# One PixArt block on one core: the guard's split, the attention's division and four layer norms change engine or order

## The chip, the cores and the metric

The kernel runs on one core of a Trainium2 chip. The metric is device time in microseconds (us) of one execution; the median of two runs of the kernel before is 238.78 us (238.42 to 239.13). Five engines work beside each other, each through its own queue in order: PE (matrix multiplies and transposes into PSUM), DVE (vector), ACT (activation functions), POOL, and SP, which here only issues DMAs. They meet only through semaphores.

## The reference, cut to what matters

Two layers over x of shape (8, 128, 128), with a condition vector and a context of the same shape. Layer zero is a norm, an attention over a prototype bank, a router with three experts and a gate. Layer one, which the change touches:

```python
x_norm = modulate(_ln(x), shift_a, scale_a)
q, k, v = split(x_norm @ W_qkv + b_qkv)                 # 16 heads of 8
attn = softmax(einsum("bhqd,bhkd->bhqk", q, k) * scale) # self attention
x = x + gate_a * ((attn @ v) @ W_proj + b_proj)
q_c = _ln(x) @ W_qc + b_qc                              # cross attention on _ln(context)
x = x + softmax(q_c k_c * scale) v_c @ W_cproj + b_cproj
x = x + gate_m * (gelu(modulate(_ln(x)) @ W_mlp1 + b_mlp1) @ W_mlp2 + b_mlp2)
# _ln(x) = (x - mean) * rsqrt(var + 1e-6), over the last axis
```

## The kernel before, in words

One program is written out step by step. A step such as ("scores", i, c) names what PE does, and ("scores_out", i, c) what DVE or ACT does with the result. START, ITEM with SIDE_WORK, and END are tables of steps (lines 58 to 130); `schedule` (line 133) joins them into one list, and every engine walks through that list and issues its own share. So the list sets the order in each queue, and an engine that waits at one step holds everything of its own that stands behind it.

The heart is a loop over 16 items: self attention of batch elements 0 to 7, then cross attention of the same eight. All 16 heads of an item are done in four groups of four heads (c = 0 to 3). The text calls the pass in which probabilities of item i are made "loop i". In it:

- PE makes the scores of item i+1, query rows by key columns (`scores_`, line 577). DVE reduces each group to its negated row maximum, the *guard* (line 911).
- DVE splits the 128x16 guard into a bf16 part and a bf16 rest (the step "guard", lines 920 and 921). PE transposes the pair (`guard_t_`, line 598) and DVE copies the result out of PSUM (line 928).
- PE makes the scores of item i again with keys in the rows (`probs1_`, line 604) and adds the transposed guard through matmuls. ACT takes the exponential twice, in float32 and float16 (lines 1103 and 1106), POOL their difference (line 1192).
- PE multiplies probabilities by values (`mix_`, line 623; values stand as three bf16 parts and a column of ones). DVE then takes the reciprocal of the sums (line 940), adds the three parts (line 941) and multiplies (line 944).

ITEM fixes this order in each queue: DVE has the four reductions of item i+1, the split, the division of item i-1 and the copy of the transposed guard; PE has the mix of item i-1 between the third and the fourth probs1 of item i, and the transpose of the guard at the end. SIDE_WORK puts the other steps of both layers (norms, projections, selections of heads, residual adds) between these.

A layer norm is: statistics on DVE (`stats`, lines 751 and 754), the inverse deviation on POOL (line 1157, and a power on line 1159), four tensor_scalar on DVE that write `hat` (line 765), four transposes on PE (line 374), and one to four ACT instructions that write `norm_t` (lines 1006 to 1015). NORMS (line 44) numbers them 0 to 10; 4 and 5 (kind "1") are those ahead of the self attention, 6 and 7 (kind "2") those ahead of the cross attention, for batch elements 0 to 3 and 4 to 7.

A PSUM bank is claimed by PE in rotation (`claim`, line 351), and PE first waits until the reader of its last contents has released it. While the loop runs, banks 6 and 7 serve all side work in turn.

Of the kernel before, what the change touches and what calls it, by code (L numbers as in the profile page):

```python
# [5 lines left out]
ALU = mybir.AluOpType  # L6
ACT = mybir.ActivationFunctionType
# [6 lines left out]
P = 128  # L14
# [22 lines left out]
for _name, _n in (("gamma", 1), ("beta", 1), ("e_b1", MH), ("gate_b1", 1), ("gate_b2", 1), ("out_b", 1), ("b_mod", 6),  # L37
# [8 lines left out]

HEADS = [("k", 0), ("q", 0), ("k", 1), ("q", 1), ("kc", 0), ("qc", 0), ("kc", 1), ("qc", 1)]
# [25 lines left out]
    ("hidden_out", 1, 1), ("hidden_out", 1, 2), ("hat_out", 4), ("delta_t_out", 0), ("proj", 1), ("hidden", 1, 4),  # L73
    ("sel", 0, 0), ("gate1_out", 1), ("stats", 4), ("sel", 0, 1), ("sel", 0, 2), ("sel", 0, 3), ("router", 1),
    ("norm", 4), ("sel", 1, 0), ("sel", 1, 1), ("proj_out", 0), ("sel", 1, 2), ("sel_out", 0, 0), ("sel", 1, 3),
# [89 lines left out]
def pixart_block(nc, x, ctx, ctx_turned, first, hidden_w, second, layer1, late, bias_rows, out):  # L165
    steps = schedule()

    with ExitStack() as stack:
# [41 lines left out]
        ident_h = sb("ident_h", [P, P], BF16)  # L210
# [17 lines left out]
        rstd = sb("rstd", [P, len(NORMS), HB])  # L228
        var_eps = sb("var_eps", [P, HB])
# [5 lines left out]
        guard = sb("guard", [P, 2, NH])  # L235
        guard_pair = sb("guard_pair", [P, 2, P], BF16)
        guard_t = sb("guard_t", [P, 2, P], BF16)
        rden = sb("rden", [P, NH])

# [29 lines left out]
        def part(at, n):  # L269
# [21 lines left out]
            "pool", "ident_made", "pair_sel_made", "diag_zero", "rstd_made", "rows_split", "values_low", "p_low",  # L291
# [44 lines left out]
        norm_turn = turns("stats")  # L336
        gated_out = [st for st in steps if st[0] == "mlp2_out" or st[0] == "attn_proj_out" and OUTS[st[1]][0] == 0]
# [8 lines left out]
        def _(pe):  # L346
# [30 lines left out]
            def hat_(n):  # L377
                k = norm_turn["stats", n]
                pe.wait_ge(S["hat_ready"], k)
                o = claim(("hat", n), "hat_t_ready", k, free())  # L380
                transposes(o, hat[:, k % 2], 0, NORMS[n][2]).then_inc(S["hat_t_made"], 1)
# [326 lines left out]
        def _(dve):  # L708
# [13 lines left out]
            dve.memset(guard_pair[:], 0.0)  # L722
            dve.memset(vals[:, :, :, :, 3 * D:VW].rearrange("p a b h o -> p (a b h o)"), 1.0)
            dve.wait_ge(S["ident_made"], 1)
            dve.tensor_copy(ident_h[:], ident[:])
# [117 lines left out]
            def expert_(b):  # L843
# [3 lines left out]
                if b == 0:  # L847
                    dve.wait_ge(S["hat_ready"], max(norm_turn["stats", 2], norm_turn["stats", 3]))
# [57 lines left out]
            def scores_(i, c):  # L906
                n = i * NC + c
                dve.wait_ge(S["scores_made"], n + 1)
                if i >= 2 and c == 0:
                    dve.wait_ge(S["guard_ready"], i - 1)  # L910
                dve.tensor_reduce(guard[:, i % 2, c * HC:(c + 1) * HC], by_batch(bank(("scores", i, c))), AX_X,  # L911
                                  ALU.max, negate=True).then_inc(S["scores_read"], 1)

            def guard_(i):
                dve.wait_ge(S["scores_read"], NC * (i + 1))
                if i == 0:
                    dve.wait_ge(S["vec_const"], 1)
                if i >= 2:
                    dve.wait_ge(S["guard_t_made"], i - 1)
                link(dve.tensor_copy(guard_pair[:, i % 2, 0:NH], guard[:, i % 2, :]))  # L920
                dve.tensor_tensor(guard_pair[:, i % 2, NH:2 * NH], guard[:, i % 2, :], guard_pair[:, i % 2, 0:NH],
                                  ALU.subtract).then_inc(S["guard_ready"], 1)

            def guard_t_(i):
                dve.wait_ge(S["guard_t_made"], i + 1)
                if i >= 2:
                    dve.wait_ge(S["scores_t_made"], NC * (i - 1))
                dve.tensor_copy(guard_t[:, i % 2, :], bank(("guard_t", i)).bitcast(BF16)[:, 0:P])\
                    .then_inc(S["guard_t_ready"], 1)

            def mix_(i):
# [8 lines left out]
                dve.reciprocal(rden[:], o[:, :, 3 * D])  # L940
# [361 lines left out]
```

## Time and profile before

| what | value |
|---|---|
| median of the runs | 238.78 us (238.42 to 239.13) |
| profiled execution, its own time | 240.96 us |
| its span in the trace | 239.2 us |
| PE busy | 197.7 us, 83% |
| DVE busy | 165.7 us, 69% |
| ACT busy | 137.4 us, 57% |
| POOL busy | 107.4 us, 45% |
| PE's granted clock, mean | 0.957 of full speed |

Busy shares are averages over stages with different limits. What decides is which engine's work ends last before another can go on; the busy time of an engine that had long been done costs nothing. An execution's time is a little longer than its span, here by 1.76 us.

### The profile page before, as it was taken

The page shows a single profiled execution, that of the slowest core. Times are in us where ns is not written, and L with a number is a line of the kernel's source. Part 1 is how long each engine was busy: PE and PEld are TensorE (multiplying, and loading weights), DVE is VectorE, ACT ScalarE, POOL GpSimd, SP SyncE. Part 2 cuts the span into 40 slices and gives each one's busy share as a digit, 9 for nine tenths or more (in the row PEclk, how much of TensorE's full clock was granted, in tenths as well). Part 3 has the DMA queues.
Part 4 walks back from the last instruction along what each step waited for, and adds up shares of the span by engine and source line. Part 5 has one row for each costly group of instructions (what it writes and reads, how often), then busy time and mean ns, then how long its engine had stood idle before and what let it go on. Part 6 is the DMA issues. An engine that isn't in the chain of part 4 may idle for free.

```text
span 239.2 us, 4248 instructions
## 1 busy us (share of the span) xinstructions
PE 197.7 (83%) x1457; PEld 127.2 (53%) x1457; DVE 165.7 (69%) x389; ACT 137.4 (57%) x290; POOL 107.4 (45%) x111
## 2 busy tenths in 40 slices
PE   1709999998999899639778879888969888869995
PEld 0306945594444596325345545555535556655583
DVE  6892488285423798984369895879897798973432
ACT  5004528914595537455447665787657777768551
POOL 1680048033200065571038671568564487876200
PEclk9976999999999999995999997999999999979999
DMA  6970000000001603100044302043421253100002
GB/s 205 401 297 0 0 4 0 1 0 3 0 0 44 157 22 88 47 0 3 3 112 107 89 15 53 22 92 89 90 54 34 62 118 90 44 4 0 0 3 88
DMA packets 7269, 14.59 MB, mean 61 GB/s; under 512 B 1488, under 2 KB 1872, under 8 KB 7120
## 3 DMA queue, kind: packets, MB, share of 16 engines
q1 hardware_dynamic: 7248, 14.32, 21.6%
q8 instruction: 12, 0.20, 0.4%
q14 instruction: 9, 0.07, 0.1%
HBM read 5.40 MB, written 0.52 MB: 25 GB/s over the span
## 4 chain that ended last, share of the span: by engine, by line
PE 48%; DVE 34%; issue 9%; DMA 4%; ACT 2%; SPq 1%; POOL 1%; DVEq 0%; ACTq 0%
DVE hat L765 8%; DVE guard L911 7%; PE banks L374 6%; PE banks L449 4%; PE banks L450 4%; PE banks L593 3%; PE banks L558 3%; PE banks L684 3%; PE banks L550 3%; PE banks L675 3%; DVE bn L751 3%; PE banks L614 2%; DMA res<-in_x_dram 2%; DVE guard_pair L920 2%; PE banks L514 2%
## 5 line engine op out<-in xcount | busy, mean ns | idle before, releaser
L1192 POOL TENSOR_TENSOR arena<-arena 128x512 f16<-128x512 f32 x64 | 73.3, 1167 | 39.2 <-ACT arena L1106 39.2
L1103 ACT ACTIVATE arena<-banks 128x512 f32<-128x512 f32 x64 | 38.7, 605 | 23.5 <-PE banks L617 23.5
L911 DVE TENSOR_REDUCE guard<-banks 128x4 f32<-128x512 f32 x64 | 41.2, 682 | 9.0 <-PE banks L593 8.6
L1106 ACT ACTIVATE arena<-banks 128x512 f16<-128x512 f32 x64 | 38.8, 606 | 0.0
L614 PE MATMUL banks<-diag,slots 128*128 128x512 f32 x64 | 30.1, 470 | 2.8 <-issue 1.9
L593 PE MATMUL banks<-diag,slots 128*128 128x512 f32 x64 | 28.8, 485 | 2.4 <-DVE res L870 0.8
L617 PE MATMUL banks<-guard_t,head_sel 128*128 128x128 bf16 x256 | 26.1, 226 | 0.0
L1184 POOL CAST vals<-vrest 128x512 bf16<-128x512 f32 x4 | 2.8, 706 | 44.6 <-DVE vrest L903 44.6
L617 PEld LDWEIGHTS banks<-guard_t,head_sel 128*128 128x128 bf16 x256 | 14.9, 100 | 14.2 <-issue 12.7
L765 DVE TENSOR_SCALAR hat<-res,moments,rstd 128x128 f32<-128x128 f32 x32 | 19.4, 868 | 3.5 <-POOL rstd L1159 3.5
L1092 ACT CAST slots<-banks 128x512 fp32r<-128x512 f32 x24 | 13.5, 592 | 12.9 <-PE banks L560 12.6
L1038 ACT ACTIVATE arena<-banks,abias 128x128 f32<-128x128 f32 x56 | 15.7, 376 | 5.1 <-PE banks L450 4.8
L558 PE MATMUL banks<-high,slot_sel 128*128 128x512 f32 x32 | 15.2, 475 | 4.1 <-DVE low L881 1.4
L374 PE MATMUL banks<-ident,hat 128*128 128x128 f32 x40 | 8.7, 353 | 11.7 <-DVE hat L765 11.7
L1157 POOL TENSOR_SCALAR var_eps<-moments 128x4 f32<-128x4 f32 (+1 forms) x11 | 2.6, 235 | 33.8 <-DVE moments L754 33.5
L614 PEld LDWEIGHTS banks<-diag,slots 128*128 128x128 f32 x64 | 12.6, 197 | 8.4 <-issue 4.6
L633 PE MATMUL banks<-vals,arena 128*128 128x25 bf16 x256 | 15.0, 174 | 0.3 <-issue 0.3
L633 PEld LDWEIGHTS banks<-vals,arena 128*128 128x128 f16 x256 | 14.2, 96 | 1.6 <-issue 1.6
L634 PE MATMUL banks<-vals,arena 128*128 128x25 bf16 x256 | 15.0, 174 | 0.0
L374 PEld LDWEIGHTS banks<-ident,hat 128*128 128x128 f32 x40 | 6.2, 183 | 15.9 <-DVE hat L765 14.7
L593 PEld LDWEIGHTS banks<-diag,slots 128*128 128x128 f32 x64 | 11.4, 193 | 5.4 <-issue 1.5
L634 PEld LDWEIGHTS banks<-vals,arena 128*128 128x128 f16 x256 | 13.8, 96 | 0.1
(146 smaller groups left out, 394.5 us busy)
## 6 DMA issues: line engine op xcount, KB each, us to landing
diag<-slots SPq DMA_DIRECT2D x48, 128.0 KB, 2.4
diag<-slots SPq DMA_DIRECT2D x32, 64.0 KB, 2.0
hidden_sb<-in_hidden_w_dram SPq DMA_DIRECT2D x1, 1348.5 KB, 8.3
layer_sb<-in_layer_dram SPq DMA_DIRECT2D x1, 768.0 KB, 10.6
late_sb<-in_late_dram SPq DMA_DIRECT2D x1, 640.0 KB, 12.0
res<-in_x_dram SPq DMA_DIRECT2D x2, 256.0 KB, 4.1
arena<-in_ctx_turned_dram SPq DMA_DIRECT2D x1, 512.0 KB, 5.4
ctx_tok<-in_ctx_dram SPq DMA_DIRECT2D x1, 512.0 KB, 9.1
```

What stands on the lines that cost most here:

```text
L374: last = pe.transpose(o[:, j * P:(j + 1) * P], src[:, b0 + j, :], ident[:, :])
L558: pe.matmul(o, slot_sel[:, k, c].rearrange("p j s d -> p (j s d)"), high[:, n % 2, :], start=True, stop=False)
L593: pe.matmul(o, slots_q[:, b, c, :], diag[:, (i - 1) % NR, 1, :, c, :], start=True, stop=True).then_inc(S["scores_made"], 1)
L614: pe.matmul(o, slots_k[:, b, c, :], diag[:, i % NR, 0, :, c, :], start=True, stop=False)
L617: last = pe.matmul(o[:, j * P:(j + 1) * P], head_sel[:, c * HC + j, :], guard_t[:, i % 2, :], start=False, stop=(j == HC - 1))
L633: pe.matmul(at, ph[:, i % 2, c, j * P:(j + 1) * P], vals[:, a, b, h, :], start=True, stop=False)
L634: last = pe.matmul(at, pl[:, i % 2, c, j * P:(j + 1) * P], vals[:, a, b, h, :], start=False, stop=True)
L765: last = dve.tensor_scalar(hat[:, k % 2, j, :], t[:, b0 + j, :], moments[:, n, j, 0:1], rstd[:, n, j:j + 1], ALU.subtract, ALU.mult)
L911: dve.tensor_reduce(guard[:, i % 2, c * HC:(c + 1) * HC], by_batch(bank(("scores", i, c))), AX_X, ALU.max, negate=True).then_inc(S["scores ...
L1103: act.activation(pf[:, n % PR, :], bank(("probs1", i, c)), ACT.Exp, scale=SCALE1)
L1106: act.activation(ph[:, i % 2, c, :], bank(("probs1", i, c)), ACT.Exp, scale=SCALE1)\
L1192: pool.tensor_tensor(pl[:, i % 2, c, :], pf[:, n % PR, :], ph[:, i % 2, c, :], ALU.subtract)\
```

## The change

Three parts.

- The guard is no longer split before the transpose. PE transposes the float32 guard (a 128x128 tile of which 16 columns are used), waiting only for the four reductions. DVE then splits it on its way out of PSUM: a cast of 16 rows to bf16, and a subtraction that writes the rest to rows 32 to 47.
- The division comes ahead of the sum of the three parts: reciprocal, a multiplication of 128x384 from PSUM into SBUF (which releases the bank), and then a sum from SBUF.
- Norms 4 to 7 are applied by ACT, as scale times x plus shift. POOL makes the shift with two more small instructions after the power. In the diff below, the last two pieces are ACT's norm and POOL's shift. The step ("norm", 4) is put before ("hat_out", 4) in START; the other three stay where they were in the list, but stand in another queue.

```diff
-            def guard_(i):
-                dve.wait_ge(S["scores_read"], NC * (i + 1))
...
-                link(dve.tensor_copy(guard_pair[:, i % 2, 0:NH], guard[:, i % 2, :]))
-                dve.tensor_tensor(guard_pair[:, i % 2, NH:2 * NH], guard[:, i % 2, :], guard_pair[:, i % 2, 0:NH],
-                                  ALU.subtract).then_inc(S["guard_ready"], 1)
             def guard_t_(i):
                 dve.wait_ge(S["guard_t_made"], i + 1)
...
-                dve.tensor_copy(guard_t[:, i % 2, :], bank(("guard_t", i)).bitcast(BF16)[:, 0:P])\
-                    .then_inc(S["guard_t_ready"], 1)
+                o = bank(("guard_t", i))[0:NH, 0:P]
+                high, low = guard_t[0:NH, i % 2, :], guard_t[2 * NH:3 * NH, i % 2, :]
+                link(dve.tensor_copy(high, o))
+                dve.tensor_tensor(low, o, high, ALU.subtract).then_inc(S["guard_t_ready"], 1)
...
-                dve.reciprocal(rden[:], o[:, :, 3 * D])
-                dve.tensor_reduce(t, o[:, :, 0:3 * D].rearrange("p h (s d) -> p h d s", s=3), AX_X, ALU.add)\
-                    .then_inc(S["mix_read"], 1)
+                link(dve.reciprocal(rden[:], o[:, :, 3 * D]))
+                scaled = thirds.rearrange("p (h x) -> p h x", h=NH)
+                dve.tensor_tensor(scaled, o[:, :, 0:3 * D], rden[:, :].unsqueeze(2).to_broadcast([P, NH, 3 * D]),
+                                  ALU.mult).then_inc(S["mix_read"], 1)
                 dve.wait_ge(S["mix_read"], i + 1)
-                dve.tensor_tensor(t, t, rden[:, :].unsqueeze(2).to_broadcast([P, NH, D]), ALU.mult)\
-                    .then_inc(S["attn_ready"], 1)
+                dve.tensor_reduce(t, scaled.rearrange("p h (s d) -> p h d s", s=3), AX_X, ALU.add)                    .then_inc(S["attn_ready"], 1)
...
             def guard_t_(i):
-                pe.wait_ge(S["guard_ready"], i + 1)
+                pe.wait_ge(S["scores_read"], NC * (i + 1))
                 o = claim(("guard_t", i), "guard_t_ready", i + 1, free())
-                pe.transpose(o.bitcast(BF16)[:, 0:P], guard_pair[:, i % 2, :], ident_h[:, :])\
-                    .then_inc(S["guard_t_made"], 1)
+                pe.transpose(o[:, 0:P], guard[:, i % 2, :], ident[:, :]).then_inc(S["guard_t_made"], 1)
...
+            def norm_(n):
+                kind, b0, nb = NORMS[n]
+                if kind not in ACT_NORMS:
+                    return
+                k = norm_turn["stats", n]
+                act.wait_ge(S["shift_made"], n - ACT_FIRST + 1)
+                act.wait_ge(S["hat_t_made"], k - 2)
+                for j in range(nb):
+                    last = act.activation(hat[:, k % 2, j, :], res[:, b0 + j, :], ACT.Identity,
+                                          scale=rstd[:, n, j:j + 1], bias=shift[:, n, j:j + 1])
+                last.then_inc(S["hat_act_ready"], 1)
...
+                if kind in ACT_NORMS:
+                    pool.wait_ge(S["rstd_made"], k)
+                    link(pool.tensor_tensor(shift[:, n, 0:nb], moments[:, n, 0:nb, 0], rstd[:, n, 0:nb], ALU.mult))
+                    pool.tensor_scalar(shift[:, n, 0:nb], shift[:, n, 0:nb], -1.0, 0.0, ALU.mult, ALU.add)\
+                        .then_inc(S["shift_made"], 1)
```

How the queues change at three places. First DVE in loop 3, a loop without side work; `guard` are the row maxima, `arena` the attention output, `first_sb` the place of the scaled thirds. Before:

```order
L911 TENSOR_REDUCE guard<-banks 128x4 [waits scores_made] x3
L920 CAST guard_pair<-guard 128x16 [waits guard_t_made,scores_read]
L921 TENSOR_TENSOR guard_pair<-guard,guard_pair 128x16 [waits vec]
L940 RECIPROCAL rden<-banks 128x16 [waits attn_ready,mix_made]
L941 TENSOR_REDUCE arena<-banks 128x128
```

and now:

```order
L921 TENSOR_REDUCE guard<-banks 128x4 [waits scores_made] x3
L942 RECIPROCAL rden<-banks 128x16 [waits attn_ready,mix_made]
L944 TENSOR_TENSOR first_sb<-banks,rden 128x384 [waits vec]
L947 TENSOR_REDUCE arena<-first_sb 128x128 [waits mix_read]
L930 CAST guard_t<-banks 16x128 [waits scores_t_made,guard_t_made]
L931 TENSOR_TENSOR guard_t<-banks,guard_t 16x128 [waits vec]
```

The division follows the reductions at once, and the guard's two instructions stand behind it, after the transpose.

Second, ACT around norm 7 in loop 9. `slots` are the selected heads of projection 6 (groups 1, then 2 and 3), `arena1` the exponentials. Before:

```order
L1092 CAST slots<-banks 128x4x128 [waits sel_made,scores_t_made]
L1103 ACTIVATE arena1<-banks 128x512 [waits p_low,scores_t_made]
L1106 ACTIVATE arena1<-banks 128x512
L1092 CAST slots<-banks 128x4x128 [waits sel_made,scores_t_made] x2
L1009 COPY norm_t<-banks 128x512 [waits hat_t_made]
```

and now:

```order
L1106 CAST slots<-banks 128x4x128 [waits sel_made,scores_t_made]
L1029 ACTIVATE hat<-res,shift,rstd 128x128 [waits hat_t_made,shift_made]
L1029 ACTIVATE hat<-res,shift,rstd 128x128 x3
L1117 ACTIVATE arena1<-banks 128x512 [waits p_low,scores_t_made]
L1120 ACTIVATE arena1<-banks 128x512
L1106 CAST slots<-banks 128x4x128 [waits sel_made,scores_t_made] x2
L1011 COPY norm_t<-banks 128x512 [waits hat_t_made]
```

The four copies of the norm and their wait for POOL's shift now stand ahead of a pair of exponentials and of two casts to `slots`.

Third, PE at the same place, in the changed kernel (the order of PE's queue is the one before):

```order
L565 MATMUL banks<-high,slot_sel 128x512 [waits slots_first,low_ready,vec_const]
L567 MATMUL banks<-low,slot_sel 128x512
L608 MATMUL banks<-ident,guard 128x128 [waits slots_rest,scores_read]
L600 MATMUL banks<-diag,slots 128x512 [waits scores_read,diag_in0]
L378 MATMUL banks<-ident,hat 128x128 [waits slots_rest,hat_act_ready]
```

The guard's transpose (line 608) needs a bank that ACT's casts to `slots` release, and the norm's transposes (line 378) stand behind it; these casts are the two that now follow the norm on ACT.

## Rows read from the trace of the kernel before

**Rows 1.** The page, chain of work that ended last: shares by engine and line.
```profile
DVE hat L765 8%; DVE guard L911 7%; PE banks L374 6%; PE banks L449 4%; PE banks L450 4%; PE banks L593 3%; PE banks L558 3%; PE banks L684 3%; PE banks L550 3%; PE banks L675 3%; DVE bn L751 3%; PE banks L614 2%; DMA res<-in_x_dram 2%; DVE guard_pair L920 2%; PE banks L514 2%
```

**Rows 2.** Timeline of DVE, loop 3: start us, us, instruction [idle before <-releaser].
```profile
123.37 2.48 DVE L911 TENSOR_REDUCE guard<-banks 128x4 f32<-128x512 f32 x4 [0.26 <-PE banks L593]
...
127.46 0.24 DVE L940 RECIPROCAL rden<-banks 128x16 f32<-128x16 f32 x1
...
128.69 0.21 DVE L928 COPY guard_t<-banks 128x128 bf16<-128x128 bf16 x1
```

**Rows 3.** Timeline of PE, loop 3.
```profile
123.40 0.40 PE L614 MATMUL banks<-diag,slots 128*128 128x512 f32 x1
...
126.60 0.48 PE L614 MATMUL banks<-diag,slots 128*128 128x512 f32 x1
...
127.60 0.23 PE L601 MATMUL banks<-ident_h,guard_pair 128*128 128x128 bf16 x1 [0.29 <-DVE guard_pair L921]
...
129.00 0.47 PE L614 MATMUL banks<-diag,slots 128*128 128x512 f32 x1 [0.60 <-issue]
```

**Rows 4.** Groups by line and shape: busy us, mean ns of one | idle before.
```profile
L921 DVE TENSOR_TENSOR guard_pair<-guard,guard_pair 128x16 bf16<-128x16 f32 x16 | 11.0, 687 | 0.5
L920 DVE CAST guard_pair<-guard 128x16 bf16<-128x16 f32 x16 | 7.2, 450 | 0.4
L941 DVE TENSOR_REDUCE arena<-banks 128x128 f32<-128x384 f32 x16 | 7.9, 492 | 0.0
L870 DVE TENSOR_TENSOR res<-res,banks 128x512 f32<-128x512 f32 x6 | 4.1, 687 | 5.4 <-PE banks L374 4.9 <-PE banks L660 0.4
L870 DVE TENSOR_TENSOR res<-res,banks 128x256 f32<-128x256 f32 x4 | 1.7, 417 | 1.6 <-PE banks L660 1.4 <-PE banks L374 0.2
L771 DVE COPY kq_w<-banks 128x128 f32<-128x128 f32 x1 | 0.3, 289 | 0.0
L1015 ACT ACTIVATE norm_t<-banks,mod 128x128 f32<-128x128 f32 x16 | 6.1, 455 | 7.9 <-PE banks L374 7.9
L1157 POOL TENSOR_SCALAR var_eps<-moments 128x4 f32<-128x4 f32 x9 | 2.1, 235 | 29.4 <-DVE moments L754 29.3 <-POOL rstd L1159 0.2
```

**Rows 5.** Timeline of POOL, ACT and PE around norm 4.
```profile
62.06 1.04 POOL L1159 TENSOR_TENSOR rstd<-var_eps,power 128x4 f32<-128x4 f32 x1
...
63.09 1.14 ACT L1038 ACTIVATE arena<-banks,abias 128x128 f32<-128x128 f32 x4 [0.57 <-PE banks L450]
...
64.60 0.60 PE L374 MATMUL banks<-ident,hat 128*128 128x128 f32 x4
```

**Rows 6.** Timeline of DVE, ACT and PE around norm 5.
```profile
103.56 3.65 DVE L765 TENSOR_SCALAR hat<-res,moments,rstd 128x128 f32<-128x128 f32 x4 [0.91 <-POOL rstd L1159]
...
102.80 0.61 ACT L1103 ACTIVATE arena<-banks 128x512 f32<-128x512 f32 x1
...
104.23 0.64 ACT L1106 ACTIVATE arena<-banks 128x512 f16<-128x512 f32 x1
108.42 1.50 ACT L1015 ACTIVATE norm_t<-banks,mod 128x128 f32<-128x128 f32 x4 [3.55 <-PE banks L374]
...
107.27 1.12 PE L374 MATMUL banks<-ident,hat 128*128 128x128 f32 x4 [3.57 <-DVE hat L765]
```

**Rows 7.** Timeline of ACT around norm 6.
```profile
144.67 0.59 ACT L1092 CAST slots<-banks 128x512 fp32r<-128x512 f32 x1 [2.00 <-PE banks L560]
145.68 0.59 ACT L1092 CAST slots<-banks 128x512 fp32r<-128x512 f32 x1 [0.42 <-PE banks L560]
```

**Rows 8.** Timeline of POOL and PE around norm 7.
```profile
175.28 1.04 POOL L1159 TENSOR_TENSOR rstd<-var_eps,power 128x4 f32<-128x4 f32 x1
...
177.15 0.22 PE L601 MATMUL banks<-ident_h,guard_pair 128*128 128x128 bf16 x1 [0.36 <-ACT slots L1092]
...
179.51 0.65 PE L374 MATMUL banks<-ident,hat 128*128 128x128 f32 x4 [1.46 <-DVE hat L765]
```

**Rows 9.** Windows of PE: stretch, length, busy us (count), granted clock, DMA share, GB/s.
```profile
107.00:113.00 6.00, 5.73 (x45) 0.50 0.01 3
```

More of the change, by code:

```diff
@@ L45 @@
          ("2", HB, HB), ("3", 0, HB), ("3", HB, 2), ("3", HB + 2, 2)]
+ACT_NORMS = ("1", "2")
+ACT_FIRST = 4
 HEADS = [("k", 0), ("q", 0), ("k", 1), ("q", 1), ("kc", 0), ("qc", 0), ("kc", 1), ("qc", 1)]
@@ L209, in pixart_block @@
         ident = sb("ident", [P, P])
-        ident_h = sb("ident_h", [P, P], BF16)
         slot_sel = sb("slot_sel", [P, 4, NC, HC, 4, D], F32R)
@@ L228, in pixart_block @@
         rstd = sb("rstd", [P, len(NORMS), HB])
+        shift = sb("shift", [P, len(NORMS), HB])
         var_eps = sb("var_eps", [P, HB])
@@ L234, in pixart_block @@
         router_p = sb("router_p", [P, NHALF, HB, E])
-        guard = sb("guard", [P, 2, NH])
-        guard_pair = sb("guard_pair", [P, 2, P], BF16)
+        guard = sb("guard", [P, 2, P])
         guard_t = sb("guard_t", [P, 2, P], BF16)
         rden = sb("rden", [P, NH])
+        thirds = first_sb[:, COLS:COLS + NH * 3 * D]
         ctx_hat_t = sb("ctx_hat_t", [P, NB * P])
@@ L336, in pixart_block @@
         norm_turn = turns("stats")
+        norm_turn_dve = {st: k + 1 for k, st in enumerate(st for st in norm_turn if NORMS[st[1]][0] not in ACT_NORMS)}
         gated_out = [st for st in steps if st[0] == "mlp2_out" or st[0] == "attn_proj_out" and OUTS[st[1]][0] == 0]
@@ L378, in hat_ @@
                 k = norm_turn["stats", n]
-                pe.wait_ge(S["hat_ready"], k)
+                if NORMS[n][0] in ACT_NORMS:
+                    pe.wait_ge(S["hat_act_ready"], n - ACT_FIRST + 1)
+                else:
+                    pe.wait_ge(S["hat_ready"], norm_turn_dve["stats", n])
                 o = claim(("hat", n), "hat_t_ready", k, free())
@@ L982, in _ @@
                     "proj_out": proj_,
-                    "sel_out": sel_, "values_out": values_, "scores_out": scores_, "guard": guard_,
+                    "sel_out": sel_, "values_out": values_, "scores_out": scores_,
                     "guard_t_out": guard_t_, "mix_out": mix_,
@@ L1123, in mlp1_ @@
                     .then_inc(S["mlp1_ready"], 1)
-            mine = {"hat_out": hat_, "v0_out": v0_, "s0_out": s0_, "p0_t_out": p0_t_, "gate1_out": gate1_,
+            mine = {"hat_out": hat_, "norm": norm_, "v0_out": v0_, "s0_out": s0_, "p0_t_out": p0_t_, "gate1_out": gate1_,
                     "hidden_out": hidden_, "probs_out": probs_, "gate2_out": gate2_, "routed_t_out": routed_t_,
@@ L1146, in _ @@
             pool.wait_ge(S["ident_made"], 1)
-            pool.tensor_tensor(pair_sel[:], ident[:, 0:NH], ident[:, NH:2 * NH], ALU.add)\
+            pool.tensor_tensor(pair_sel[:], ident[:, 0:NH], ident[:, 2 * NH:3 * NH], ALU.add)\
                 .then_inc(S["pair_sel_made"], 1)
@@ L1158, in stats_ @@
                                         ALU.add))
-                pool.tensor_tensor(rstd[:, n, 0:nb], var_eps[:, 0:nb], power[:, 0:nb], ALU.pow)\
-                    .then_inc(S["rstd_made"], 1)
+                made = pool.tensor_tensor(rstd[:, n, 0:nb], var_eps[:, 0:nb], power[:, 0:nb], ALU.pow)
+                made.then_inc(S["rstd_made"], 1)
+                if kind in ACT_NORMS:
+                    pool.wait_ge(S["rstd_made"], k)
+                    link(pool.tensor_tensor(shift[:, n, 0:nb], moments[:, n, 0:nb, 0], rstd[:, n, 0:nb], ALU.mult))
+                    pool.tensor_scalar(shift[:, n, 0:nb], shift[:, n, 0:nb], -1.0, 0.0, ALU.mult, ALU.add)\
+                        .then_inc(S["shift_made"], 1)
             def anchor_(_):
```

25 lines of the change are left out of this document (12 added, 13 removed).

## Prediction

> **What bounds the kernel now.** I read the chain of waits first. No engine holds it: the two DVE entries at its head are the norms' tensor_scalar (line 765, 8%) and the guard's reductions (line 911, 7%), and the rest is PE work in many small shares [rows 1]. So the end is set by hand-overs, and each has to be looked at where it stands. I then read DVE and PE beside each other in a loop without side work. From the first reduction at 123.37 to the end of the guard's copy at 128.90 DVE has no gap [rows 2]; PE waits 0.29 us for the split pair before the transpose, and its next loop begins at 129.00, 5.60 us after this one at 123.40 [rows 3]. That looks like a loop bound by DVE. But PE gives DVE the mix only shortly before its fourth probs1 at 126.60 [rows 3], so the division could not have begun much before 126.8, and it did begin at 127.46 [rows 2]. That 0.66 us is all the lateness that DVE has there. Last I read the four norms that move, each with the queue that it leaves and the one that it enters.
>
> **Prices.** Per item the split costs DVE 0.45 + 0.69 = 1.14 us in the mean [rows 4]; all of it goes. The new cast of 16x128 from PSUM I price as the nearest copy of that width, 0.29 [rows 4], with 0.21 as the lower end (the narrower bf16 copy it replaces [rows 2]); the subtraction behind it, one operand in PSUM, also 0.29, with 0.42 as the upper end (the add of twice the width [rows 4]). With 0.03 for the wait between them the copy-out takes 0.61 instead of 0.21: +0.40. The multiplication of 128x384 lies between the adds of 256 and of 512 columns, 0.42 and 0.69, so 0.55 [rows 4]; the sum from SBUF I take at the 0.49 that it takes from PSUM, upper end 0.69 for a longer DVE operation [rows 4]. With the reciprocal's 0.24 the division becomes 1.28; it was 128.69 - 127.46 = 1.23 [rows 2]. POOL's shift is two instructions of 0.235 [rows 4], about 0.62 with a wait before each. Four ACT copies with two pointer operands took 1.50 [rows 6]; the bounds are 1.14, for four with one pointer [rows 5], and 4 x 0.455 = 1.82 without overlap [rows 4]. The transposes in float32 and the changed memsets at the start lie beside other work and count nothing; if the cover went, each would be under 0.1.
>
> ScalarE pays more for a source in SBUF than in PSUM, says the Trainium skill, VectorE: DVE Perf Modes, section "The TRN2 errata": 224 cycles against 172 ahead of the elements, an estimate of 0.17 us for four. No row shows a pair to compare. By it norms 4, 6 and 7 would add 0.5 us and the time would be 238.3 instead of the sum below.
>
> **Quiet loops** (3, 4, 7, 8 and 11). The division starts at 126.8 instead of 127.46, takes 1.28, the copy-out 0.61, and PE follows 0.1 later as now: 126.8 + 1.28 + 0.61 + 0.1 = 128.8 instead of 129.00. The rest of the split's 1.14 us becomes idle time of DVE that waits for the mix. Five times -0.2: **-1.0**. With the upper ends (+0.13, +0.14, +0.20) the term is five times +0.3.
>
> **Loops in which DVE has something else behind the guard or the division that PE waits for** (1, 5, 6, 12 and 14: the residual's delta, selected heads, transposes of the attention output). There the split comes off nearly whole and the longer copy-out goes on: -1.14 + 0.40 + 0.05 = -0.69. I take -0.65, as PE is last in parts of them: **-3.25**.
>
> **Places where PE waits for the copy-out alone**, or for the division alone at the end (start of loop 3, loops 10 and 13, the last two divisions): +0.05 to +0.4 each, together **+0.6**.
>
> **Norm 4.** rstd is made at 63.10, the shift 0.62 later at 63.72; ACT is free at 64.23 and its copies end at 65.73. PE had the transposes at 64.60 without a wait [rows 5] and now starts them at 65.75: **+1.15**, with PE's queue full behind it.
>
> **Norm 5.** rstd came at 103.53 and DVE then took 3.65 us [rows 6]. Now the shift comes at 104.15, the copies end at 105.67; the two pairs of exponentials that stood ahead (102.80 to 104.87, 2.07 us [rows 6]) come behind them, and the copy-out of the transposes starts at 107.7 instead of 108.42: **-0.7**. The exponentials are late, but nobody waits for them before that.
>
> **Norm 6.** Its shift is long made. ACT casts the second selected group at 144.67 to 145.26, and the cast at 145.68 [rows 7] now stands behind 1.50 us of copies: 146.7. PE's transposes of this norm need the bank that this cast frees: **+1.0**.
>
> **Norm 7.** The power ends at 176.32, the shift at 176.94. ACT reaches the norm earlier and stands still until then; the copies end at 178.44, a pair of exponentials takes to 179.4, the next cast to 180.0. The guard's transpose on PE waited for just that cast at 177.15 [rows 8]; now it starts at 180.1. Two score matmuls later come the norm's transposes, at 180.75 instead of 179.51 [rows 8]: **+1.25**.
>
> **Sum.** -1.0 - 3.25 + 0.6 + 1.15 - 0.7 + 1.0 + 1.25 = -0.95. The profiled execution had 240.96 us, so 240.0; the median of the runs lies 2.18 lower, so **237.8 us**.
>
> **Rivals.** *DVE is the bound of every loop.* For it: no gap from 123.37 to 128.90 [rows 2]. Against it: the fourth probs1 at 126.60, with the mix just ahead [rows 3]. Then each of 16 items gives 0.69: -11.0 plus the norms' 2.7, 230.5 us. Chance 0.10.
>
> *Norm 5 keeps the clock up.* PE waited 3.57 us for this norm [rows 6], and then worked at a granted clock of 0.50, the level of 1.2 GHz, from 107 to 113 [rows 9]. With hat made at 105.7 the wait is 2.0 us. If the clock then stays at 2.4 GHz, most of the 5.73 busy us there shrink to half, but part hangs on ACT and DVE: I take -2.3, so 235.5. If the loops also give a little more, it passes -2%. Chance 0.20.
>
> *ACT's queue and a clock that falls, slower.* At norm 7 PE has nothing from 176.8, where its 0.36 us of waiting began [rows 8], to 180.1: 3.3 us, nearly the wait after which the clock was low at norm 5. If the clock falls there too, some 6 us of PE work at half speed cost 2 to 3 us more; with norm 5's fall kept, -0.95 + 2.7 = +1.75, or 240.5. It decides from the point at which ACT's cast ends after about 179.5. Chance 0.15.
>
> *The new DVE work is no shorter than the old.* With the upper prices, quiet loops give +1.5 and the others five times -0.2: that is 2.5 + 2.25 above the terms taken, so -0.95 + 4.75 = +3.8, 241.6 us, at most; half way it is +1.4, 240.2. For it: the new instructions read PSUM, and their forms are not in this trace. Against: the old ones took 0.45 and 0.69 for 16 columns [rows 4], so width did not set their time. Chance 0.12.
>
> The forecast itself has 0.43, between 236.3 and 239.2.
>
> **How the numbers follow.** The range 234.0 to 241.0 leaves out the first rival (0.10) and some 0.08 of the upper ends of the last two. Two per cent, about what a measurement of this kernel can tell from no change, is 4.8 us: faster than 234.0 takes the first rival and 0.03 of the second, 0.13; slower than 243.6 only the two slow rivals together, 0.03; the rest, 0.84, lies within.
>
> **What would show it.** In quiet loops a gap of DVE between the fourth reduction and the reciprocal, near 0.9 us, and a period near 5.4 us instead of 5.60; if the period falls under 5.0, the bound was DVE. At norm 4 a PE wait of 1.1 us before the transposes of hat. At norm 7 ACT idle until the shift and PE idle until the cast. The granted clock after norm 5 and after norm 7 tells the two clock rivals. The forecast is wrong if the division or the copy-out costs over 0.4 us more than priced, or if ACT's copies take over 2 us.

## Result, and the profile after

The changed kernel takes 241.60 us (median of 15 runs, 240.73 to 242.85) against 239.62 us for the kernel before (14 runs). The ratio is 1.0084, with a 95% interval of 1.0058 to 1.0109: slower by 0.8%, where 0.4% faster was forecast. Medians here and below are of all runs of a kernel, while a ratio and its interval leave out runs that fell in a slower state, and compare with runs of the kernel before taken beside them. 241.6 lies outside the range of 234.0 to 241.0. The before runs shown with the forecast had a median of 238.78, so 0.84 us of the 3.8 between 237.8 and 241.6 is that median; the rest, 2.9 us, is the change.

The profiled execution of the changed kernel takes 242.12 us with a span of 240.2. Its page, the granted clock in 40 slices and the chain that answers to [rows 1]:

```profile
PEclk9967999999999999985999999999985999999999
...
DVE hat L773 7%; PE banks L378 5%; PE banks L620 5%; PE banks L521 4%; PE banks L600 4%; PE banks L557 3%; PE banks L623 3%; PE banks L456 3%; PE banks L457 3%; PE banks L690 3%; PE banks L565 3%; PE banks L681 3%; DVE bn L757 3%; DMA res<-in_x_dram 2%; ACT hat L1029 2%
```

The guard's split has left the chain, its reductions have dropped out of the chain's first fifteen entries, and ACT's norms have entered them. The clock falls twice inside the attention, at slices 18 to 19 (norm 5) and 30 to 31 (norm 7), counted from 1 at 6 us each.

**A quiet loop.** DVE in loop 3, which answers to [rows 2] (start us, us, instruction, idle before):

```profile
126.56 0.26 DVE L942 RECIPROCAL rden<-banks 128x16 f32<-128x16 f32 x1 [0.98 <-PE banks L640]
126.86 0.56 DVE L944 TENSOR_TENSOR first_sb<-banks,rden 128x384 f32<-128x384 f32 x1
127.45 0.62 DVE L947 TENSOR_REDUCE arena<-first_sb 128x128 f32<-128x384 f32 x1
127.98 0.27 DVE L930 CAST guard_t<-banks 16x128 bf16<-16x128 f32 x1
128.29 0.28 DVE L931 TENSOR_TENSOR guard_t<-banks,guard_t 16x128 bf16<-16x128 f32 x1
```

And PE there, for [rows 3]:

```profile
123.10 0.47 PE L620 MATMUL banks<-diag,slots 128*128 128x512 f32 x1
...
128.67 0.47 PE L620 MATMUL banks<-diag,slots 128*128 128x512 f32 x1 [1.00 <-issue]
```

DVE now stands 0.98 us before the reciprocal, as forecast, but the loop's period, from one first probs1 to the next, is 5.57 us against 5.60: division (126.56 to 127.98, 1.42) and copy-out (0.59, to 128.57) follow one another where PE waits for both.

**The norms.** Norm 4 ([rows 5]), norm 5 ([rows 6]), norm 6 and norm 7 ([rows 7, 8]): the transposes of hat on PE, and the guard's transpose at norm 7.

```profile
65.60 0.66 PE L378 MATMUL banks<-ident,hat 128*128 128x128 f32 x4 [1.04 <-ACT hat L1029]
...
106.13 0.81 PE L378 MATMUL banks<-ident,hat 128*128 128x128 f32 x4 [2.12 <-ACT hat L1029]
...
146.65 0.63 PE L378 MATMUL banks<-ident,hat 128*128 128x128 f32 x4 [1.30 <-ACT slots L1106]
...
178.87 0.45 PE L608 MATMUL banks<-ident,guard 128*128 128x128 f32 x1 [3.33 <-ACT slots L1106]
```

ACT's queue at norm 7 shows why PE stood 3.33 us:

```profile
175.65 1.65 ACT L1029 ACTIVATE hat<-res,shift,rstd 128x128 f32<-128x128 f32 x4 [1.41 <-POOL shift L1178]
177.20 0.57 ACT L1117 ACTIVATE arena<-banks 128x512 f32<-128x512 f32 x1
177.68 0.58 ACT L1120 ACTIVATE arena<-banks 128x512 f16<-128x512 f32 x1
178.16 1.06 ACT L1106 CAST slots<-banks 128x512 fp32r<-128x512 f32 x2
```

ACT idles 1.41 us for the shift, copies for 1.65, serves a pair of exponentials, and only then casts the selected slots whose PSUM bank the guard's transpose needs. Behind that the granted clock falls. Windows (us, PE busy, PEld, DVE, ACT, POOL, PEclk, DMA share, GB/s), the same two stretches, first of before, then of after:

```profile
178.00:182.00 4.00, 2.54 (x14) 1.44 (x13) 3.48 (x8) 1.57 (x3) 0.75 (x2) 1.00 0.36 90
182.00:186.00 4.00, 3.57 (x49) 2.62 (x49) 2.91 (x4) 3.23 (x6) 3.28 (x3) 1.00 0.00 0
```

```profile
178.00:182.00 4.00, 3.13 (x13) 2.53 (x14) 1.85 (x4) 1.80 (x4) 1.15 (x1) 0.52 0.20 48
182.00:186.00 4.00, 3.99 (x16) 2.01 (x16) 1.68 (x3) 2.60 (x5) 1.15 (x1) 0.62 0.07 17
```

0.52 and 0.62 mean that most of these eight microseconds ran at 1.2 GHz, the lower of the two levels.

Where the two traces part, by the start of each loop's first probs1, before and after: loop 3 at 123.40 and 123.10, loop 9 at 169.15 and 167.93, loop 10 at 179.93 and 180.79, loop 11 at 188.55 and 190.94. The change was 1.22 us ahead at loop 9 and 2.39 behind at loop 11; loops 9 and 10 together cost 3.61.

### The profile page after: what moved, and what is told of

It reads as the page before. It is cut to its first block, busy times and chain, and to the rows that moved or that the text cites. A ratio compares the mean times of both kernels' runs of the same rounds, so it can differ in the third digit from the quotient of the medians.

```text
span 240.2 us, 4226 instructions
## 1 busy us (share of the span) xinstructions
PE 196.5 (82%) x1457; PEld 125.7 (52%) x1457; DVE 150.2 (63%) x357; ACT 143.3 (60%) x306; POOL 108.5 (45%) x119
## 4 chain that ended last, share of the span: by engine, by line
PE 56%; DVE 21%; ACT 8%; issue 8%; DMA 4%; POOL 1%; SPq 1%; ACTq 0%; DVEq 0%
DVE hat L773 7%; PE banks L378 5%; PE banks L620 5%; PE banks L521 4%; PE banks L600 4%; PE banks L557 3%; PE banks L623 3%; PE banks L456 3%; PE banks L457 3%; PE banks L690 3%; PE banks L565 3%; PE banks L681 3%; DVE bn L757 3%; DMA res<-in_x_dram 2%; ACT hat L1029 2%
## 5 line engine op out<-in xcount | busy, mean ns | idle before, releaser
L620 PE MATMUL banks<-diag,slots 128*128 128x512 f32 x64 | 30.8, 482 | 4.8 <-issue 3.5
L600 PE MATMUL banks<-diag,slots 128*128 128x512 f32 x64 | 29.3, 494 | 1.9 <-DVE res L878 0.8
L378 PE MATMUL banks<-ident,hat 128*128 128x128 f32 x40 | 7.7, 320 | 11.7 <-DVE hat L773 7.2
L565 PE MATMUL banks<-high,slot_sel 128*128 128x512 f32 x32 | 14.6, 457 | 3.1 <-DVE guard_t L931 1.1
L889 DVE SCALAR_TENSOR_TENSOR low<-banks,first_sb,high 128x512 fp32r<-128x512 f32 x8 | 6.0, 746 | 15.1 <-ACT high L1096 15.1
L942 DVE RECIPROCAL rden<-banks 128x16 f32<-128x16 f32 x16 | 4.1, 257 | 15.6 <-PE banks L640 15.6
```

Of the source, the lines that this page charges most:

```text
L378: last = pe.transpose(o[:, j * P:(j + 1) * P], src[:, b0 + j, :], ident[:, :])
L565: pe.matmul(o, slot_sel[:, k, c].rearrange("p j s d -> p (j s d)"), high[:, n % 2, :], start=True, stop=False)
L600: pe.matmul(o, slots_q[:, b, c, :], diag[:, (i - 1) % NR, 1, :, c, :], start=True, stop=True).then_inc(S["scores_made"], 1)
L620: pe.matmul(o, slots_k[:, b, c, :], diag[:, i % NR, 0, :, c, :], start=True, stop=False)
```

## Experiments

The theory was: **A**, guard and division bring what was forecast, or a little less, and the loss is the norms on ACT, norm 7 above all, by a wait and the clock behind it. The rivals: the new DVE work is too long (B1), or the parts cost what they cost wherever they stand (B2).

**e1: the guard's part alone.** The changed kernel with `mix_` as before and `ACT_NORMS` empty.

> The kernel before with the guard's part of the change alone (float32 transpose, split on leaving PSUM); division and norms as before. Theory A (the guard's part is the gain, the new division eats it): in quiet loops the division starts 3.46 us after the loop's first probs1, takes the old 1.23, the copy-out 0.61, and PE follows 0.10 later, so the period is 5.40 instead of 5.60; loops with side work behind the guard give some 0.7 each; in all 239.6 - 1.0 - 3.3 + 0.6 = about 236, ratio 0.985 (0.980 to 0.992). Rival B (the longer copy-out eats what the split gave back, whatever the division): period 5.55 to 5.60, 238.8 to 240, ratio 0.997 to 1.002.

239.96 us, ratio 0.9993 (0.9952 to 1.0033). The quiet period was 6.06, longer than either theory had it. DVE, GpSimd and PE in loop 3:

```profile
125.08 0.49 DVE L941 TENSOR_REDUCE arena<-banks 128x128 f32<-128x384 f32 x1
125.60 1.29 DVE L944 TENSOR_TENSOR arena<-arena,rden 128x128 f32<-128x128 f32 x1
126.82 0.27 DVE L928 CAST guard_t<-banks 16x128 bf16<-16x128 f32 x1
...
123.35 4.55 POOL L1209 TENSOR_TENSOR arena<-arena 128x512 f16<-128x512 f32 x4 [1.04 <-ACT arena L1118]
...
127.50 0.47 PE L618 MATMUL banks<-diag,slots 128*128 128x512 f32 x1 [1.50 <-issue]
```

The old multiplication of 128x128 takes 1.29 us here, and it begins just as the third of GpSimd's four subtractions does (1.14 us each, 123.35 to 127.90). It takes 0.29 or 0.30 in the eight items at whose start GpSimd runs no subtraction or is about to end one. In loop 3 of the kernel before it took 0.62:

```profile
128.15 0.62 DVE L944 TENSOR_TENSOR arena<-arena,rden 128x128 f32<-128x128 f32 x1
...
125.23 4.55 POOL L1192 TENSOR_TENSOR arena<-arena 128x512 f16<-128x512 f32 x4 [0.68 <-ACT arena L1106]
```

It began there 2.92 us after the first subtraction, not 2.25, and so half a microsecond before the third one ended. In both traces its time is what is left of the running subtraction and about 0.15 us: 0.47 left gave 0.62, 0.83 gave 0.97, 1.14 gave 1.29. The guard's part brought the division to a worse place in GpSimd's work, and that ate the gain. Neither theory had this.

**e2: the division alone.** The kernel before with this, in short:

```diff
-dve.tensor_reduce(t, parts in PSUM, ALU.add); dve.tensor_tensor(t, t, 1/den)
+dve.tensor_tensor(scaled, parts in PSUM, 1/den); dve.tensor_reduce(t, scaled, ALU.add)
```

> The kernel before with the new division alone (multiplication from PSUM, sum of the three parts behind it). Theory A (the division got longer by 0.19 us, 1.23 to 1.42, and it stands in the chain from mix to the next loop): period of quiet loops 5.75 to 5.80, and 10 to 16 items pay 0.19 each: 241.5 to 242.6, ratio 1.008 to 1.013. Rival B (the division is as long as before or its length is hidden): 239.2 to 240.0, ratio 0.998 to 1.002.

240.79 us, ratio 1.0051 (1.0014 to 1.0088), quiet period 5.79. The period is theory A's, 0.19 longer; the time is above B's and below A's, so that fewer items pay than the ten I had taken as the least.

**e3: the norms alone.** `ACT_NORMS = ("1", "2")` and norm 4's step moved, with guard and division as before.

> The kernel before with layer one's norms on ACT alone (norm 4's step moved as in the change); guard and division as before. Theory A (ACT's queue makes PE wait at norms 4 and 7, and at norm 7 long enough that the granted clock falls after it): norm 4 +1.2, norm 5 -0.7 (less if the clock stays low there), norm 6 0 to +1, norm 7 +1.3 and 2.3 more if the clock falls: 241.3 to 244.0, ratio 1.007 to 1.018, with a granted clock under 0.7 somewhere in the 6 us after norm 7's transposes. Rival B (the norms are worth their 8 us of DVE in a kernel whose DVE is tight, and the loss of the whole change lies elsewhere): 237 to 239, ratio under 0.998.

244.32 us, ratio 1.0209 (1.0164 to 1.0254): theory A, at its upper end. In the trace the clock was 0.59 from 182 to 186, after norm 7. The norms alone cost 4.7 us, more than twice what the whole change loses.

**e4: the changed kernel with norm 7 on DVE.**

```diff
-ACT_NORMS = ("1", "2")
+ACT_NORMS = (4, 5, 6)
```

> The changed kernel with norm 7 alone back on DVE (norms 4, 5 and 6 stay on ACT). Theory A (PE's wait of 3.33 us at norm 7 for ACT's casts behind its copies, and the clock that falls behind it, cost some 3.6 us of the changed kernel): PE waits under 1 us ahead of the guard's transpose there, the granted clock from 178 to 186 stays at 1.00, and the time is 238.0 to 239.0, ratio to the kernel before 0.993 to 0.998. Rival B (the clock falls there, or in the next stage, for another reason; the wait was only its place): 240.5 to 242, ratio 1.004 to 1.010, with the same stretch, or another of 6 us within the 20 us behind, under 0.7.

239.73 us, ratio 1.0010 (0.9976 to 1.0044): 1.9 us back, less than A asked and more than B. PE waited 0.36 us for ACT's cast instead of 3.33, but the clock did fall, for a shorter time:

```profile
178.00:182.00 4.00, 3.86 (x13) 2.16 (x13) 2.54 (x6) 1.73 (x4) 1.13 (x1) 0.62 0.27 66
182.00:186.00 4.00, 3.85 (x49) 2.82 (x49) 2.43 (x5) 3.29 (x6) 2.16 (x3) 0.95 0.00 0
```

The remaining wait for hat was 1.14 us. In e6 below, with 1.11 us at the same place, the clock stayed at 1.00; with 1.14 it stayed up in e1 and fell in e2. What separates them is open.

**e5: GpSimd out of the way.** e1 with GpSimd's subtraction cut from 512 to 4 columns; the kernel leaves out the low part of the probabilities, so only its times are read.

> The kernel of e1 (guard's part alone, old division) in which GpSimd's subtraction of 128x512 is cut to 4 columns from the third item on, with the two buffers of the low parts zeroed before: the low part of the probabilities is left out, so the time is read for the old division's multiplication alone. Theory A (that multiplication reads two operands from SBUF and stands still while a GpSimd instruction runs): it takes 0.29 us in all sixteen items instead of 1.28 in the quiet ones, and the quiet period falls from 6.06 to 5.1 or less. Rival B (it is slow for another reason: ScalarE's exponentials beside it, or the wait behind the sum): it still takes over 1 us in quiet loops, period 5.9 to 6.1.

224.89 us in one run, quiet period 5.06. The multiplication over all sixteen items, in e1 and then in e5 (busy us, mean ns):

```profile
L944 DVE TENSOR_TENSOR arena<-arena,rden 128x128 f32<-128x128 f32 x16 | 12.2, 761 | 0.5
```

```profile
L944 DVE TENSOR_TENSOR arena<-arena,rden 128x128 f32<-128x128 f32 x16 | 4.7, 292 | 0.5
```

Theory A: 0.29 us in every item once GpSimd is nearly idle. The same holds for the norms on DVE. Norm 5's four tensor_scalar took 3.75 us in e6 (3.65 in [rows 6]); in e5 they take:

```profile
102.78 1.11 DVE L771 TENSOR_SCALAR hat<-res,moments,rstd 128x128 f32<-128x128 f32 x4 [0.90 <-POOL rstd L1171]
```

This is what the Trainium skill, SBUF — State Buffer, section "Who interferes with whom", says: a VectorE instruction with two SBUF inputs contends with a GpSimd instruction that reads SBUF, tensor_scalar can contend too, a tensor_reduce never does, and the loser blocks for the whole instruction. The trace agrees: 0.29 against 1.29, 1.11 against 3.75, and the new sum from SBUF (a reduction) at 0.62 in all sixteen items.

**e6: guard and division, no norm on ACT.** `ACT_NORMS = ()`, norm 4's step in its old place.

> Guard's part and new division together, all norms on DVE as before. Theory A (the two need each other: the new division has no operand pair in SBUF, so that the guard's gain is not eaten by GpSimd; and the norms on ACT cost what e3 shows): 239.6 x 1.0084 / 1.021 = 236.7, ratio 0.985 to 0.991. Rival B (parts add up as they were alone, 0.999 and 1.005, and the norms are nearly free once DVE has room): 240.6, ratio 1.002 to 1.007.

236.43 us, ratio 0.9868 (0.9819 to 0.9917): theory A. Guard alone 0.999, division alone 1.005, together 0.987. The new division is longer by itself, but none of its instructions waits for GpSimd (each keeps its time within 0.02 us in all sixteen items of the changed kernel).

**e7: the guard early.** e6 with the guard's transpose and copy-out ahead of the mix in all items (shortened; the side work behind a step moves along with it):

```diff
-("guard", 1), ("mix", -1), ("mix_out", -1), ("probs1", 0, 3), ("probs1_out", 0, 3), ("guard_t", 1), ("guard_t_out", 1)]
+("guard", 1), ("guard_t", 1), ("guard_t_out", 1), ("mix", -1), ("mix_out", -1), ("probs1", 0, 3), ("probs1_out", 0, 3)]
```

> The kernel of e6 with the guard's transpose and its copy-out moved ahead of the mix in each item, into the 0.98 us in which DVE waits for the mix. Theory A (the chain mix, division, copy-out, next loop's first probs1 is the bound): the copy-out's 0.62 us leaves it, the quiet period falls from 5.57 to 4.9 to 5.1, and with ten or more such loops the time is 230 to 233, ratio 0.960 to 0.972. Rival B (another bound stands just behind: GpSimd's four subtractions of 1.16 with their wait, or DVE's reductions behind the division): period 5.3 to 5.5, 234.5 to 236.5.

243.62 us, ratio 1.0180 (1.0126 to 1.0234): both theories missed. Loop 3 took 4.56 us as A asked, but the loops with side work grew: loop 0 took 11.57 instead of 9.63, loop 5 13.54 instead of 11.33, loop 14 7.15 instead of 5.76. PE takes its queue in order, and now stood before the guard's transpose while DVE had other work. That is argued from the order, not tested by itself, and in this trace the granted clock also fell, to 0.57 from 133 to 137 and from 143 to 147, so loop 5 did not grow by the order alone.

**e8: e7 with norm 5 on ACT.**

> The kernel of e7 with norm 5 alone on ACT. Theory A (norm 5 is the one norm that gained by the move, since DVE's copies waited there behind other work and ACT had room): 0.5 to 1.5 us less than e7. Rival B (its gain was only that DVE was crowded there; with the guard early there is nothing to gain, and the exponentials behind it come late): no less than e7, up to 1 us more.

241.73 us, ratio 1.0047 (1.0001 to 1.0093), 1.9 us under e7 by the medians and 3.2 by the ratios: A's sign, more than its size. But the profiled spans were 239.6 and 239.2, the other way round, and both kernels' runs spread over 4 to 5 us; it is weak evidence, and e11 finds no gain with e6's order.

**e9: the guard early in quiet loops only.** e6 with e7's order in loops 3, 7, 8, 11 and 13.

> The kernel of e6 with the guard's transpose and copy-out ahead of the mix only in loops 3, 7, 8, 11 and 13, where e7's trace showed shorter periods (4.56, 5.11, 6.18, 5.22, 5.87 instead of 5.57, 5.58, 6.54, 5.56, 6.29); everywhere else the order of e6. Theory A (e7 lost only because PE, in order, stood before the guard's transpose in the loops with side work): the five gains of 0.3 to 1.0 stay, in all -2.5, so 236.4 - 2.5 = 234, ratio 0.974 to 0.980. Rival B (the loops behind are held by something else, the attention output's division or the granted clock, and take the gains back): no less than e6, 236 to 237.5.

233.62 us, ratio 0.9761 (0.9716 to 0.9806): theory A. It beats both kernels, the one before by 2.4%. DVE in loop 3, quiet period 4.58:

```profile
125.67 0.28 DVE L940 CAST guard_t<-banks 16x128 bf16<-16x128 f32 x1 [0.42 <-PE banks L618]
125.98 0.28 DVE L941 TENSOR_TENSOR guard_t<-banks,guard_t 16x128 bf16<-16x128 f32 x1
126.46 0.26 DVE L952 RECIPROCAL rden<-banks 128x16 f32<-128x16 f32 x1 [0.20 <-PE banks L650]
```

The copy-out lies in the time in which DVE had waited for the mix; 0.98 us of idle time became 0.42 + 0.20. In the traces the five loops gave 0.99, 0.57, 0.20, 0.08 and 0.42, two of them less than the 0.3 that was asked at least, and loop 14 took 0.61 more.

**e10: norm 7 behind the casts on ACT.** The changed kernel, one step moved:

```diff
-("sel_out", 6, 1), ("norm", 7), ("sel", 6, 3)],   (9, 20): [("sel_out", 6, 2), ("sel_out", 6, 3)]
+("sel_out", 6, 1), ("sel", 6, 3)],   (9, 20): [("sel_out", 6, 2), ("sel_out", 6, 3), ("norm", 7)]
```

> The changed kernel with all four norms on ACT, but norm 7's step moved on ACT from ahead of the last two casts of the selected slots to behind them. Theory A (the loss at norm 7 is PE's wait of 3.33 us for those casts, and the granted clock that falls behind it): the guard's transpose waits under 1 us, the clock from 178 to 186 stays at 1.00, and 2 to 3 us of the changed kernel come back: 238.6 to 239.6, near e4's 239.7. Rival B (norm 7 is late on ACT wherever it stands, the wait only goes over to the transposes of hat, and the clock falls all the same): 240.8 to 242.

238.96 us, ratio 0.9990 (0.9958 to 1.0022): theory A, 2.6 us of the changed kernel back by the medians, 2.3 by the ratios, by the order of one engine. PE, ACT and the clock there:

```profile
176.89 0.30 PE L608 MATMUL banks<-ident,guard 128*128 128x128 f32 x1 [0.36 <-ACT slots L1106]
...
178.82 0.66 PE L378 MATMUL banks<-ident,hat 128*128 128x128 f32 x4 [1.03 <-ACT hat L1029]
...
177.12 1.65 ACT L1029 ACTIVATE hat<-res,shift,rstd 128x128 f32<-128x128 f32 x4
...
178.00:182.00 4.00, 3.17 (x19) 1.93 (x19) 1.83 (x3) 3.03 (x8) 1.66 (x2) 1.00 0.33 82
```

The casts run in the time in which ACT had waited for the shift, and ACT no longer waits for it.

**e11: norm 5 alone on ACT, on e6.** `ACT_NORMS = (5,)`.

> The kernel of e6 with norm 5 alone on ACT. Theory A (hat comes 1.5 us earlier, but PE then runs the projections behind it at half clock from 106 to 113, where e6 does it from 108 to 111, so nothing is gained): 236.2 to 237.2, within 0.3% of e6, and in the trace hat's transposes some 1.5 us earlier against the sums of squares than in e6, with the first probs1 of loop 3 no earlier. Rival B (the prediction's -0.7 holds for norm 5 by itself): 235.4 to 235.9.

236.91 us, ratio 0.9888 (0.9852 to 0.9923), 0.5 over e6: theory A within the spread. Hat was transposed 5.03 us after its sums of squares began instead of 6.57, yet loop 3 began 22.95 after them instead of 21.51. The clock, first e6, then e11:

```profile
110.00:113.00 3.00, 2.53 (x4) 0.77 (x4) 1.04 (x2) 2.20 (x4) 1.15 (x1) 0.77 0.00 0
113.00:116.00 3.00, 2.46 (x8) 1.19 (x8) 1.62 (x3) 1.19 (x3) 0.00 (x0) 1.00 0.00 0
```

```profile
110.00:113.00 3.00, 3.00 (x5) 0.84 (x3) 0.75 (x1) 1.26 (x2) 0.76 (x1) 0.50 0.00 0
113.00:116.00 3.00, 2.49 (x6) 1.19 (x5) 1.35 (x2) 0.70 (x2) 0.00 (x0) 0.50 0.00 0
```

**e12: work for PE in its wait.** The changed kernel with 20 unused matmuls of the identity ahead of the guard's transpose of item 10.

> The changed kernel with 20 matmuls of the identity by itself (128x128, result unused, written to the scores' bank that is free by then) in front of the guard's transpose of item 10, where PE waits 3.33 us at norm 7: some 2.6 us of work in the wait, and nothing else is changed. Theory A (part of the loss at norm 7 is the granted clock that falls after PE stood still): the clock from 178 to 186 stays at 1.00, item 11's first probs1 comes some 1.5 to 2 us earlier against norm 7's sums of squares (18.61 in the changed kernel, 14.76 without the norms on ACT), and the time is 239.6 to 240.6. Rival B (the clock falls anyway, or all of the loss is the wait itself): 241.3 or more, and still about 18.6 from the sums of squares to that probs1.

241.15 us, ratio 1.0069 (1.0038 to 1.0099): between the two forecasts, only 0.45 back. The filler (recorded as 40 matmuls) took 4.63 us instead of 2.6 and held the guard's transpose 0.99 us longer than the wait had: it starts 7.53 us after norm 7's sums of squares instead of 6.54.

```profile
176.63 4.63 PE L610 MATMUL banks<-ident 128*128 128x128 f32 x40
181.09 0.27 PE L612 MATMUL banks<-ident,guard 128*128 128x128 f32 x1
...
182.10 0.47 PE L624 MATMUL banks<-diag,slots 128*128 128x512 f32 x1
...
178.00:182.00 4.00, 4.00 (x37) 3.87 (x35) 0.56 (x2) 2.45 (x6) 1.16 (x1) 1.00 0.17 40
182.00:186.00 4.00, 3.58 (x23) 2.08 (x22) 3.06 (x5) 3.52 (x7) 1.31 (x2) 1.00 0.20 50
```

The mechanism of A is shown all the same: with PE at work the clock stayed at 1.00. From the guard's transpose to loop 10's first probs1 PE took 1.01 us instead of 1.92 (178.87 to 180.79), and loop 10 took 8.65 instead of 10.15, so the fall of the clock cost 0.91 + 1.50 = 2.4 us. The stretch from norm 7's sums of squares to loop 11 is 14.76 us in e6, 18.61 in the changed kernel and 17.19 here; without the 0.99 by which the filler was too long it would be 16.2 (an estimate from these rows). Of the 3.85 us between e6 and the changed kernel, 2.4 are then the clock and 1.4 the wait itself. The medians gave back less than this trace, 0.45 against 1.42; why is open.

## Why the prediction was wrong

**Sum by parts.** Guard and division were to bring -1.0 - 3.25 + 0.6 = -3.65; e6 brought 3.2 by its ratio (2.0 to 4.3). The four norms were to cost +2.7; the changed kernel against e6 costs 5.2. So the terms that failed are those of the norms, by 2.5 us. (In the profiled executions the stretches of the four add up to 6.9 over e6, so what follows by stretch shows where the loss lies, and its size only roughly.)

**Norm 7** was the step that failed: +1.25 forecast, the price of the wait alone, with nothing for the clock. The place, the wait and its length (3.3) were right; 3.33 us was measured. What I left to a rival with a chance of 0.15 was what happened: the clock fell, to 0.52 and 0.62. The stretch from the sums of squares to loop 11 grew by 18.61 - 14.76 = 3.85 us; by e12 1.4 of it is the wait, near the forecast, and 2.4 the clock, for which the rival had 2 to 3. In medians e10 recovers 2.6. The rival said +1.75 and 240.5 and is 0.2 off in its change (+1.98 measured). Its evidence had been in hand: the wait of 3.57 us at norm 5 [rows 6] was followed by a granted clock of 0.50 [rows 9], so it deserved the larger share.

**Norm 5**, forecast -0.7. Against the kernel before it came about: the output of the transposes started at 107.90 instead of 108.42, and from the sums of squares to the start of loop 3 there are 21.99 us instead of 22.60, 21.63 in e3, where the norms alone move. Beside guard and division it brought nothing: e6 without the move has 21.51, 0.48 less than the changed kernel, and e11, which is e6 with the move, 22.95; the medians of e6 and e11 show no gain either. The projections behind the norm ran at a low clock in all of these, for longer in e11 than in e6; why is open. This also answers the rival by which norm 5 keeps the clock up: PE's wait fell from 3.57 to 2.12 us, near the 2.0 that it gave, and the clock from 107 to 113 was 0.50 as before.

**Norm 4**, forecast +1.15: hat's transposes moved from 4.22 to 5.42 us after the sums of squares, +1.20, and the start of loop 0 from 22.33 to 23.57. **Norm 6**, forecast +1.0: loop 5 took 12.60 instead of e6's 11.33, +1.27, with PE waiting 1.30 us for the cast as described. Against the kernel before nothing of it is seen (12.64), since before had a fall of the clock there (0.57 from 144 to 148) that the changed kernel doesn't have.

**Quiet loops**, forecast -0.2 each: -0.03 in loops 3, 7 and 11, -0.12 in 8, -0.14 in 4. DVE's gap of 0.98 came as described. The reciprocal began 3.46 us behind the loop's first probs1 instead of 3.40, and the division was mis-sized, 1.42 instead of 1.28 up to the cast: the sum from SBUF takes 0.62, not 0.49, and each of the two links costs 0.03 more.

```profile
L947 DVE TENSOR_REDUCE arena<-first_sb 128x128 f32<-128x384 f32 x16 | 9.9, 621 | 0.6
L944 DVE TENSOR_TENSOR first_sb<-banks,rden 128x384 f32<-128x384 f32 x16 | 8.9, 559 | 0.6
L931 DVE TENSOR_TENSOR guard_t<-banks,guard_t 16x128 bf16<-16x128 f32 x16 | 4.5, 279 | 0.6
L930 DVE CAST guard_t<-banks 16x128 bf16<-16x128 f32 x16 | 4.4, 272 | 5.9 <-PE banks L608 5.8
```

The other prices held against [rows 4]: multiplication 0.56 (0.55), cast 0.27 (0.29), subtraction 0.28 (0.29). ACT's four copies took 1.65, not 1.50: here the trace agrees with the Trainium skill, VectorE: DVE Perf Modes, section "The TRN2 errata", and the estimate of 0.17 us more that I had worked out from it, rather than with the row that was taken.

**Loops with work behind the guard**, forecast -0.65 each: loop 6 -0.57, loop 14 -0.53, loop 1 -0.30, loop 5 a part of what norm 6 hid, loop 12 -0.34. The sign of the term was right; of the 2.60 forecast for four of these loops 1.74 came. Loop 13 lost 0.21, as one of the places where PE waits for the division. That e6 still comes near the forecast's total is in part luck: in the profiled executions its loop 5 is 1.31 us shorter than before (11.33 against 12.64), and with it the fall of the clock at norm 6 went away.

**The other rivals.** DVE as the bound of every loop is ruled out by its 0.98 us of idle time in loop 3. For new DVE work that is no shorter than the old, the forecast has a slip: -0.95 + 4.75 = +3.8 gives 242.6, not 241.6 us, so that its agreement with the measured 241.60 is chance. e6, faster by 1.3% with all of that work, speaks against it.

**What I took for a price and was a wait.** The split of 16 columns cost 0.45 + 0.69 in the mean [rows 4], and I wrote that width did not set it, but did not ask what did. In the trace before its subtraction takes 0.17 or 1.08 us and nothing between, and the 1.08 stand where one of GpSimd's subtractions runs:

```profile
108.66 0.18 DVE L921 TENSOR_TENSOR guard_pair<-guard,guard_pair 128x16 bf16<-128x16 f32 x1
...
126.46 1.08 DVE L921 TENSOR_TENSOR guard_pair<-guard,guard_pair 128x16 bf16<-128x16 f32 x1
```

The first has no GpSimd instruction beside it; the second began 0.11 us into the subtraction that ended at 127.51. The change is good there not because it does less: of the five DVE instructions of the new division and copy-out four read PSUM, the fifth is a reduction, and none of them is longer beside GpSimd. That one operand in SBUF is not enough for this shows in the old cast of 16 columns (line 920): it reads one, and took from 0.14 to 1.02. For the split this is read from the traces, not tested by a run, and e1 shows the guard's part alone worth nothing. My sum came near for this part because the new forms were priced by rows that read PSUM; the forecast does not mention GpSimd's share in the old prices, so that is luck.

## To carry to other kernels

An instruction whose duration is not explained by its width may be waiting inside it: lay the rows of the other engines beside it before its mean goes into a sum. When work moves to another engine, what stands behind it in that engine's queue is what has to be priced first, and a step that waits goes behind those that don't (e10: 2.3 to 2.6 us for one step). If the new wait on TensorE is as long as one after which the same trace already shows a low clock, the low clock belongs in the forecast.

## What was not expected of the hardware

- A DVE multiplication of 128x128 from SBUF took from 0.29 to 1.29 us by where it fell among GpSimd's subtractions of 1.16 us (the kernel before, e1, e5); the four DVE instructions of a norm took 1.11 or 3.75.
- A longer one that looks alike stands at the start, in the kernel before and in all the others. Four tensor_scalar of a norm take 7.39 us, two of them over 6.6 each, and these end 0.1 us behind GpSimd's memset; PE waits 6.33 us for the four. No run here moves the memset, so the cause is not shown, but this lies on the chain that ended last, in the share of line 765 [rows 1].

```profile
10.54 7.39 DVE L765 TENSOR_SCALAR hat<-res,moments,rstd 128x128 f32<-128x128 f32 x4
...
10.36 6.92 POOL L1163 MEMSET diag<- 128x8192 f32 x1
```

- With GpSimd nearly idle the whole program ran at a mean granted clock of 1.00 and took 224.89 us (e5, one run). PE's wait for norm 5 was 1.03 us there, 3.56 in e1; whether that kept the clock up was not tested.
- Runs of one kernel differ in where the clock falls: the before runs had mean granted clocks from 0.936 to 0.986, with 238.5 to 239.6 us at 0.986, 237.7 to 239.5 at 0.971 and 239.1 to 241.5 at 0.957. The changed kernel's three runs at 0.979 took 241.6 to 242.9, no less than those at 0.956; what they lost there is open, since only one execution was profiled.
